# Transposes on TensorE, the bias chain amid the V tiles, and broadcast rows, routing products and filtered weights placed anew, in a two-layer transformer kernel

**Profiler page.** The page is one execution under the profiler, slowest core; times in us unless marked ns, Lnnn a source line. Parts: engine busy times, 40 slices in busy tenths (PEclk is TensorE's granted clock), DMA queues, the critical chain, the costliest instruction groups (busy, mean ns, idle before and its releaser), DMA issues.

```text
span 5093.6 us, 56340 instructions; the slowest of 8 cores (5078.2 to 5093.6 us)
## 1 busy us (share of the span) xinstructions
PE 4596.6 (90%) x20692; PEld 1766.6 (35%) x20692; DVE 2313.8 (45%) x3839; ACT 2467.9 (48%) x2843; POOL 1119.9 (22%) x1123
## 2 busy tenths in 40 slices
PE   4688787999999998999998898999999998999999
PEld 2222224444422222444443222444442222244444
DVE  4787755455112343434474554555511234343445
ACT  2466651233298887122224788233329878812221
POOL 1037742234211200023110101334321110001300
PEclk9778898999999999999999899999999999999999
DMA  8656554333133422231260211533311112132102
GB/s 180 168 166 201 181 165 154 127 108 111 43 65 67 78 79 58 89 83 28 62 190 12 69 57 61 188 112 110 110 44 30 38 51 71 42 104 65 46 34 91
DMA packets 335207, 476.00 MB, mean 93 GB/s; under 512 B 194590, under 2 KB 233696, under 8 KB 325216
## 3 DMA queue, kind: packets, MB, share of 16 engines
q1 hardware_dynamic: 307568, 431.80, 28.1%
q0 software_dynamic: 27376, 40.60, 5.1%
HBM read 383.93 MB, written 99.09 MB: 95 GB/s over the span
## 4 chain that ended last, share of the span: by engine, by line
PE 73%; DVE 11%; DMA 5%; ACT 4%; issue 3%; POOL 3%; SPq 1%; DVEq 0%; ACTq 0%; POOLq 0%
PE pall L190 73%; ACT arena L201 4%; DVE arena L217 3%; DVE arena L204 2%; DVE arena L214 2%; POOL arena L204 1%; DMA arena<-l0f_wfcT 1%; POOL arena L208 1%; DVE cols L221 1%; DMA arena<-arena 1%; DMA arena<-x_in 1%; DVE cols L537 1%; DVE cols L538 1%; SPq L233 1%; DMA arena<-l0f_w2T 1%
## 5 line engine op out<-in xcount | busy, mean ns | idle before, releaser
L190 PE MATMUL pall<-arena 128*128 128x512 bf16 (+4 forms) x20668 | 4593.1, 385 | 479.5 <-DVE arena L204 111.3
L190 PEld LDWEIGHTS pall<-arena 128*128 128x128 bf16 (+3 forms) x20668 | 1762.3, 100 | 3304.0 <-issue 1782.3
L201 ACT ACTIVATE arena<-pall,cols 128x1024 bf16<-128x1024 f32 (+3 forms) x2096 | 1969.4, 1012 | 1018.6 <-PE pall L190 1011.8
L204 DVE TENSOR_TENSOR arena<-arena 128x512 f32<-128x512 f32 (+5 forms) x980 | 659.6, 678 | 901.3 <-ACT arena L201 715.4
L201 ACT ACTIVATE arena<-pall 128x512 bf16<-128x512 f32 (+1 forms) x432 | 278.2, 644 | 1241.3 <-PE pall L190 1241.1
L204 POOL TENSOR_TENSOR arena<-arena 128x512 f32<-128x512 f32 (+1 forms) x472 | 561.1, 1190 | 865.5 <-ACT arena L201 431.8
L204 POOL TENSOR_TENSOR cols<-cols 128x1 f32<-128x1 f32 (+2 forms) x282 | 190.0, 674 | 1851.6 <-DVE cols L208 1538.8
L217 DVE COPY arena<-pall 128x512 f32<-128x512 f32 (+1 forms) x258 | 165.2, 681 | 424.7 <-PE pall L190 423.1
L217 DVE CAST arena<-pall 128x512 bf16<-128x512 f32 (+1 forms) x160 | 118.5, 741 | 447.6 <-PE pall L190 447.4
L217 POOL CAST arena<-arena 64x512 bf16<-64x512 f32 (+1 forms) x136 | 83.5, 614 | 909.7 <-DVE arena L217 848.4
L208 POOL TENSOR_SCALAR arena<-arena,cols 128x512 bf16<-128x512 f32 x128 | 227.3, 1787 | 40.5 <-DMA arena<-l0f_wfcT 19.4
(11 more groups left out here) (55 smaller groups left out, 551.5 us busy)
## 6 DMA issues: line engine op xcount, KB each, us to landing
arena<-wfc_scr SPq DMA_DIRECT2D x64, 1024.0 KB, 5.5
z_scr<-arena SPq DMA_DIRECT2D x96, 512.0 KB, 2.6
arena<-z_scr SPq DMA_DIRECT2D x96, 512.0 KB, 4.1
arena<-x_in SPq DMA_DIRECT2D x64, 512.0 KB, 5.6
arena<-l0f_wfcT SPq DMA_DIRECT2D x64, 512.0 KB, 4.9
arena<-l0f_w2T SPq DMA_DIRECT2D x64, 512.0 KB, 4.4
arena<-w_scr SPq DMA_DIRECT2D x8, 2048.0 KB, 15.0
arena<-wqf_scr SPq DMA_DIRECT2D x64, 256.0 KB, 2.6
```

Of the source, the lines that this page charges most:

```text
L190: return self.pe.put(lambda e: e.matmul(out, lhsT, rhs, start=start, stop=stop), after, signal)
L201: lambda e: e.activation(out, in_, func, bias=bias, scale=scale), after)
L204: return q.put(lambda e: e.tensor_tensor(out, a, b, op), after)
```

**Starting point.**

- median of 3 runs: 5098.64 us
- profiled execution: its time, the span of its slowest core: 5095.15 us, 5093.6 us
- TensorE busy: 4596.6 us (90%)
- VectorE, ScalarE, GpSimd busy: 2313.8, 2467.9, 1119.9 us
- TensorE idle ahead of its products: 479.5 us
- chain that ended last: TensorE, VectorE, DMA, ScalarE: 73%, 11%, 5%, 4%
- mean granted clock of TensorE: 0.955 of full speed
- mean weight load of TensorE (20668 of them, overlapping products): 100 ns
- granted clock from 160 to 200, 200 to 240, 240 to 280 us: 0.96, 0.66, 0.52
- DMA share and rate from 0 to 40, 40 to 80, 80 to 120 us: 1.02, 0.82, 0.81; 188, 155, 189 GB/s
- TensorE waits from 123 to 280 us for VectorE L204, ScalarE L201: 34.6 us, 15.4 us
- TensorE waits from 280 to 700 us for VectorE L204, L217, L214 (tiles, columns): 33.9, 22.1, 11.6 and 9.6 us

**Task.**

```python
def L0_attn(x):
    cq = gelu(x @ wq + bq)
    ckv = gelu(x @ wkv + bkv)
    q = gelu(concatenate([cq @ wqc + bqc, rope(x @ wqr + bqr)]))   # 896 + 128 columns
    k = gelu(concatenate([ckv @ wkc + bkc, rope(x @ wkr + bkr)]))
    v = ckv @ wv + bv
    return causal_softmax(q @ k.T / 8) @ v @ wo + bo               # 16 heads of 64

def absmean(W):
    gamma = mean(abs(W)) + EPS
    return sign(W / gamma) * minimum(round(abs(W / gamma)), 1.0)

def L0_ffn(x):
    return layernorm(gelu(x @ absmean(W_fc).T)) @ absmean(W_proj).T  # 1024 -> 4096 -> 1024

def L1_attn(x):   # 16 heads of 64; q and k pass through irfft(rfft(t) * sigmoid(mask_logits))
    return softmax(filtered(x @ w_q) @ filtered(x @ w_k).T / 8) @ (x @ w_v) @ w_out + b_out

def L1_ffn(x):    # q, k, v each from a depth-4 tree that routes a token to one of 16 small networks
    return softmax(fff_q(x) @ fff_k(x).T / 32) @ fff_v(x)

# x: 16 sequences of 2048 tokens, 1024 columns, float32
x = x + layernorm(L0_attn(layernorm(x)))
x = x + layernorm(L0_ffn(layernorm(x)))
x = x + layernorm(L1_attn(layernorm(x)))
x = x + layernorm(L1_ffn(layernorm(x)))
```

**Modification.** The input tiles of the first sequence are transposed by TensorE into banks 6 and 7 and copied out by ScalarE; the second sequence keeps the transposing DMA, but its loads and normalization are emitted ahead of the third score stage's end. In the first sequence the projections `wq` and `wkv` are loaded and multiplied ahead of the rotary ones. In block a the small chain that makes the softmax bias is put amid the last V tiles, which use two pairs of banks in turn. The causal masks of all but the first query block are emitted a step later, the reciprocal is cut in four, one of two output evictions goes to ScalarE in the first sequence, and the number of background steps per attention step goes from 2 to 3 (1 on the diagonal of the later query blocks). In block b the broadcast rows are loaded in the first group and summed after the first output tile, the feed-forward's second weight is loaded in smaller pieces, and the filtered query weights are prepared in the second group instead of the first. The routing products of block c wait 9 us of modelled time.

The diff, cut to its core:

```diff
         s[1].free = [e]
+        p_tok[i] = e
+        if qb == 0:
+            emit_mask(i)
+
+    def emit_mask(i):
+
+        qb, c, kt, off, last = steps[i]
         if causal and kt >= 4 * qb:
-            dd = pt[j][:, :, off:off + 128]
+            dd = pt[i % 3][:, :, off:off + 128]
             tri = dims(k.tri, [[0, 2], [1, 128]])
-            e = k.tt(k.dve, dd, dd, tri, ALU.mult, [e, k.t_tri])
-        p_tok[i] = e
+            p_tok[i] = k.tt(k.dve, dd, dd, tri, ALU.mult, [p_tok[i], k.t_tri])
 
     def emit_pv(i):
...
         par = state["npair"] % 2
         state["npair"] += 1
-        w0 = k.copy(k.dve, stg[par][:, 0:512], k.ps(k.ob[0].idx), [tok, stg_free[par]])
+        if act_copy:
+            w0 = k.activ(stg[par][:, 0:512], k.ps(k.ob[0].idx), AF.Identity,
+                         after=[tok, stg_free[par]])
+        else:
+            w0 = k.copy(k.dve, stg[par][:, 0:512], k.ps(k.ob[0].idx), [tok, stg_free[par]])
         w1 = k.copy(k.dve, stg[par][:, 512:1024], k.ps(k.ob[1].idx), [tok, stg_free[par]])
         k.ob[0].free = [w0]
...
+        if part == 0:
+            while k.zone["rec_used"]:
+                k.idle()
+            k.zone["rec_used"] = True
+
+        cols = slice(part * 128, (part + 1) * 128)
 
         def frec(e):
             with k.nc.allow_low_precision(reason="recip"):
-                return e.reciprocal(rec, sums)
+                return e.reciprocal(k.rec[0:16, cols], sums[:, cols])
         r = k.dve.put(frec, [toks, k.zone["rec"]])
+        if part < 3:
+            state["late"][4] += 1
+            return
+        state["late"] = None
         k.zone["sum"] = [r]
         k.side.add(finish(qb, r, evac))
 
     for i in range(len(steps)):
         emit_s(i)
+        if i >= 1 and steps[i - 1][0]:
+            emit_mask(i - 1)
         if i >= 2:
             emit_pv(i - 2)
         if state["late"]:
             emit_recip()
-        rs, rb = rate(steps[i][0], i)
+        rs, rb = rate(steps[i][0], i, causal and steps[i][2] >= 4 * steps[i][0])
         k.tick(0.55 + 0.55 * (512 - steps[i][3]) / 512, rs, rb)
+    emit_mask(len(steps) - 1)
     emit_pv(len(steps) - 2)
     emit_pv(len(steps) - 1)
...
     oks = []
-    yield from k.pause(2.0)
+    yield from k.pause(7.0 if qb == NQB - 1 else 2.0)
     for c in range(8):
         (b,) = yield from k.take()
...
     st["wload"] = wload
     at = A_KB[seq]
+    if seq == 0:
+
+        k.identb = k.bf(113, 128)
+        k.t_identb = k.dma(k.identb, d["c_ident"], k.landing(), q=k.gp)
+        wload("l0_wq", at["wq"], 8, 256)
+        yield
+        wload("l0_wkv", at["wkv"], 8, 256)
     wload("l0_wqr", at["wqr"], 8, 256)
-    yield
-    if seq == 0:
-        st["wstart"] = [st["x3"]]
     st["cosb"] = k.bf(at["cos"], S)
     st["sinb"] = k.bf(at["sin"], S)
     st["cos"] = k.dma(st["cosb"], d["c_cos"], land(k, "cos"), st["wstart"],
...
     st["sin"] = k.dma(st["sinb"], d["c_sin"], land(k, "sin"), st["wstart"],
                       q=k.gp)
     wload("l0_wkr", at["wkr"], 8, 256)
-    wload("l0_wq", at["wq"], 8, 256)
-    wload("l0_wkv", at["wkv"], 8, 256)
     if seq == 0:
         emit_late_consts(k)
+    else:
+        wload("l0_wq", at["wq"], 8, 256)
+        wload("l0_wkv", at["wkv"], 8, 256)
     wload("l0_wqc", at["wqc"], 2, 896)
 
...
-    xb = [k.bf(52 + 2 * i, 1024) for i in range(4)]
+
+    xb = [k.bf(kb, 1024) for kb in ((G_KB, G_KB + 2, POST_KB + 8, POST_KB + 10) if seq else
+                                    (52, 54, 56, 58))]
     xl = [land(k, f"pre{i}") for i in range(4)]
     bl = [land(k, f"preb{i}") for i in range(4)]
     nmr = k.named("a_nmr", 4)
     xfree = [[st["wstart"]] for _ in range(4)]
-    bfree = [[start] for _ in range(4)]
+    bfree = [[st["wstart"]] for _ in range(4)]
     x_tok = {}
 
...
                     after=[n, bfree[i]])
         xfree[i] = [a]
+        s["free"] = [a]
         if t + 4 < NT:
             load(t + 4)
         yield
-        w = k.dmat(k.XT[:, :, tile_rows(t)], xb[i], bl[i], [a, start])
-        bfree[i] = [w]
+        while not start and seq:
+            yield True
+        if seq == 0:
+
+            yield from k.pause(1.5)
+            b = k.bank[6 + t % 2]
+            for dc in range(8):
+                ds = slice(dc * 128, (dc + 1) * 128)
+                tok = k.tr(k.psbf(b.idx)[:, ds], xb[i][:, ds], k.identb,
+                           [a, k.t_identb, b.free] if dc == 0 else (), dc == 7)
+            w = k.activ(k.XT[:, :, tile_rows(t)], v3(k.psbf(b.idx), 8, 128), AF.Identity,
+                        after=[tok])
+            b.free = [w]
+            bfree[i] = [tok]
+        else:
+            w = k.dmat(k.XT[:, :, tile_rows(t)], xb[i], bl[i], [a, start])
+            bfree[i] = [w]
         st["xin"][t] = w
         live.remove(t)
...
         k.side.add(head)
         first = emit_a_weights(k, 0)
         next(first)
-        while k.astate["xin"][2] is None:
+        emit_biases(k)
+        while k.astate["xin"][3] is None:
             k.idle()
         next(first, None)
...
     cq = v3(k.bf(129, 2 * S), 2, S)
     ckv = v3(k.bf(137, 2 * S), 2, S)
-    state = {"n": 0, "ring": list(k.bank)}
+    state = {"n": 0, "ring": k.bank[0:6] if seq == 0 else list(k.bank)}
 
     def group(lhs, rhs, nk, after):
...
-    for nq in range(NQB):
-        while any(xin[t] is None for t in range(4 * nq, 4 * nq + 4)):
-            k.idle()
...
-            tr_done = a3
+            state["tr"] = a3
+        return tok
+
+    def content(nq, cs, xts):
         for name, bname, dst in (("l0_wq", "l0_bq", cq), ("l0_wkv", "l0_bkv", ckv)):
             wv_, wt = w[name]
...
+    for nq in range(NQB):
+        while any(xin[t] is None for t in range(4 * nq, 4 * nq + 4)):
+            k.idle()
+        cs = slice(nq * 512, (nq + 1) * 512)
+        xts = [xin[t] for t in range(4 * nq, 4 * nq + 4)]
+        for part in ((content, rotary) if seq == 0 else (rotary, content)):
+            pe_stage1 = part(nq, cs, xts)
+        tr_done = state["tr"]
         if seq == 0 and nq == 1:
             k.bg.add(emit_quant_all(k))
...
+    vslots = [(k.bank[6], k.bank[7])]
 
     def v_tile():
         t = len(vtoks)
-        s = (k.bank[6], k.bank[7])
-        ps = k.ps(6, 2)
+        s = vslots[t % len(vslots)]
+        ps = k.ps(s[0].idx, 2)
         for half in range(2):
             hs = slice(half * 512, (half + 1) * 512)
...
               dims(k.i16[0:16, :], [[0, 4], [1, 16]]), ALU.mult, [m2, k.t_i16])
+
+    vslots.append((k.bank[4], k.bank[5]))
+    while len(vtoks) < NT - 3:
+        v_tile()
     tok = k.mm(k.ps(0)[:, 0:64], k.ones[0:16, :], pr16, True, True,
                [m3, k.t_ones, k.bank[0].free], True)
     nb32 = k.named("a_nb", 32)
     m4 = k.red(nb32, k.ps(0)[:, 0:64].rearrange("p (a b) -> p a b", b=2), ALU.max, [tok])
     k.bank[0].free = [m4]
     m5 = k.tt(k.gp, nb32, nb32, dims(k.half[:, 0:1], [[0, 32]]), ALU.pow, [m4])
-
     while len(vtoks) < NT:
         tok = v_tile()
...
                    lambda qb: m6, lambda qb: qk[0], qk[1], a, finish,
-                   lambda qb, i: (1, 2))
+                   lambda qb, i, diag: (1, 1 if diag and qb else 3), act_copy=seq == 0)
     if seq == 0:
         while "qz_done" not in zone:
...
                           ALU.subtract, [tok, a, tt_, otfree[o]])
                 t1free[r] = [b]
+                if hs.start == 0:
+                    yield
             zone["qfree"][j] = [b]
             if i + 2 < 32:
...
           k.dma(m[0:33, 1:2], d["c_dftk"], k.landing())]
-    yield
+    yield from k.pause(20.0)
 
     a = k.activ(m[0:33, 0:1], m[0:33, 0:1], AF.Exp, scale=-1.0, after=lt)
...
     toks = [load(0), load(1)]
+    yield from k.pause(12.0)
     for c in range(8):
         W = Ws[c % 2]
...
 
-    def w2_load(i, after):
-        w2_toks.append(k.dma(W2[:, 8 * i:8 * i + 8, :], d["w2"][:, 8 * i:8 * i + 8, :],
-                             land(k, f"w2_{i}"), [after, zone["w2_st"]]))
-    for i in range(2):
-        w2_load(i, zone["vfree"])
+    def w2_load(i, n, after):
+        tok = k.dma(W2[:, 4 * i:4 * (i + n), :], d["w2"][:, 4 * i:4 * (i + n), :],
+                    land(k, f"w2_{i}"), [after, zone["w2_st"]])
+        w2_toks.extend([tok] * n)
+    for i in (0, 2):
+        w2_load(i, 2, zone["vfree"])
+    lo = k.f32(147, 1024)
+    bc = []
     kfree = [k.last_qk]
     xt_last_mm = None
...
-            if len(w2_toks) == 2 and not k.side.gens:
-                for i in range(2, 4):
-                    w2_load(i, [zone["vfree"], zone["o"], zone["wo"]])
+            if len(w2_toks) == 4 and not k.side.gens:
+                for nm, ap, row in (("u", ubc, 0), ("v", vbc, 1), ("l", lo, 2)):
+                    for h in range(2):
+                        src = d["uv"][32 * h + row:32 * h + row + 1, :]
+                        src = bass.AP(src.tensor, src.offset, [[0, P], [1, 512]])
+                        bc.append(k.dma(ap[:, h * 512:(h + 1) * 512], src,
```

(75 more changed lines are left out.)

**Effect.** Change in run time: -2.9%.

The changed kernel took 4945.06 and 4947.31 us where the kernel before took 5093.27 to 5098.64: a ratio of 0.9706, with a 95% interval of 0.9678 to 0.9735, or 150 us less.

The account below looks back on a forecast made before the run. TensorE was taken as the bound, busy 90% of the span, so only its idle time (479.5 us) and lowered clock could be won. Terms 18 + 22 + 16 + 18 + 4 = 78 us took 5,098.6 to 5,021 us, range 4,980 to 5,065.

Parts of the forecast that it names:

- the start of the second sequence and the later routing: Last term of the sum: these two parts of the change together were forecast to gain 4 us.
- the lowered clock: TensorE's reduced clock, named with its 479.5 us idle time as all that can be won; no separate term in the sum.
- The head: Start of the kernel, where the first product waits 58.1 us for a transposing DMA: net gain 18 us.
- the bias chain: Last V tiles of block a: second pair of banks and chain amid tiles gain 11 us per sequence, 22 in all.
- The start near 32 us: First product, after input tiles and two weights load, estimated to start near 32 us, 26 us earlier.
- The feared growth of the 8.7 us wait: Stage after the head: loads of the quantized weights still hold it back, so its 8.7 us wait may grow.
- Broadcast rows and filtered weights: Ahead of the filter's products: 15.7 us wait for a VectorE memset goes with rows loaded earlier, summed later; 16 us.
- The attention of the first sequence: Faster quantization issue, ScalarE eviction and later masks act on 77 us of TensorE waits: perhaps 18 us with the clock.
- The 9.0 us wait at the start of block b: Taken as a wait for the first filtered weights, acted on by the first-sequence attention changes; inside that term's 18 us.
- The way to slower: Denser quantization on VectorE and GpSimd delays evictions and masks over the first attention: about 5,180 us; slower by over 2%: 0.03.

**Why the prediction was wrong.**

The kernel gained 150 us where 78 were forecast, and 4945 us lies below the forecast range of 4,980 to 5,065. The direction was right; the chance of 0.73 for "within 2%" was too high. Below, the gain of a stage is read from the times at which the traces reach the same product of TensorE, as a mean of six cores.

**The main cause: block c was left out of the sum.** The forecast gave "the start of the second sequence and the later routing" 4 us together, and the reciprocal in pieces nothing. This is the term that failed. The two blocks c (the attention of the second layer, one per sequence) gained 73.9 us, half of the outcome. The kernel before with only the three pieces that act there (routing products 9 us later, the reciprocal in four pieces, a later last finish) took 5021 us instead of 5096, and gained 73.0 us in these blocks. With the routing wait alone it took 5055.7 us instead of 5100.1, so this one line is worth 44 us. The routing products had been put into TensorE's queue as soon as the transposes of their tiles had been issued, and the queue stood still until the data were there: 4.2, 4.9, 4.4 and 7.4 us in the first sequence, 24.0 us in the second. The attention's products, which were ready, lay behind them. Issued later, no routing product waits for this DMA. The transposing DMA itself takes 3.1 us (median, issue to landing) in both kernels. The Trainium skill, in "DMA: Bandwidth & Descriptors", under its rules for kernel authors, says to issue a DMA early, compute, and wait on its semaphore late; the trace agrees, as here only the place of the wait moved. The reciprocal in pieces gave 11.7 us in the blocks c when tried alone. The other 14 us of their gain came with the later last finish or with the three together; the share of each is open.

**How it could have been read.** The list of TensorE's waits of the kernel before had this line (us in total, times, longest):

```profile
PE pall L190 <- DMA arena<-arena: 106.5, 10, 58.1
```

Two of these waits, 61.6 us, lie in the first 123 us. The other 44.9 us, in eight waits, are the routing's, and the forecast never asked where they were. The measured gain of the routing wait, 44 us, is of that size.

**The clock.** The forecast named the lowered clock but put almost nothing in for it. TensorE's busy time fell by 46.8 us with 128 instructions more, a third of the whole gain. In the two blocks c 64.3 us passed at half clock before and 3.4 after, and the busy time for the same products fell by 20.7 us, the idle time by 53.1. In the first attention, on the slowest core, the granted clock went from 0.84 to 0.86, and busy time fell by 17.7 us (369.1 to 351.4) where waits fell by only 9.4 us (93.9 to 84.5).

**The head and the bias chain of the first sequence.** Forecast 18 us for the head. The start near 32 us came at 27.8. On the mean of the cores the first projection came 30.8 us earlier; behind it 6.1 us were lost again, with the transposes and two waits for weights, so the head gained 24.7. With the transposes back on the DMA the start was 44.8 us and the kernel took 4966 us, so the transposes on TensorE are worth 16 to 20 us after their own cost. The feared growth of the 8.7 us wait behind the stage didn't come: it was 5.2 us. The bias chain was forecast at 11 us per sequence. The same 34 products around it took 26.4 us before and 17.0 after in the first sequence, 26.1 and 15.2 in the second, a gain of 9.4 and 10.9 us. This step was right.

**Block a of the second sequence.** It gained 24.2 us: 10.9 by the bias chain, 13.4 in its attention. The kernel before with the reciprocal in four pieces alone gained 11.0 us in this attention (2.1 of idle time and 9.0 of busy time, with 29.2 us at half clock instead of 55.1), a term that the forecast put at nothing. The start of the second sequence, up to the bias chain, took 102.1 us in both kernels.

**Broadcast rows and filtered weights.** Forecast 16 us; measured a gain of 7.9 us in the first sequence and a loss of 9.4 us in the second. The mechanism was right. VectorE stood idle for the rows, and the memset that the filter's products need lay behind the sum in its queue:

```profile
816.44 1.23 DVE L204 TENSOR_TENSOR arena<-arena 128x1024 f32<-128x1024 f32 x1 [24.32 <-DMA arena<-uv_scr]
...
820.54 0.17 DVE L225 MEMSET arena<- 128x128 f32 x1
```

In the changed kernel TensorE's 15.7 us for this memset are gone. The Trainium skill, in "Perfetto Trace Analysis", under the tensor engine's instruction, calls VectorE's queue strictly first in, first out; the trace agrees, with the memset held behind a sum it doesn't need. But the six broadcasts now stood ahead of four pieces of the second feed-forward weight, and TensorE waited 15.0 us for these in the first sequence and 12.7 us in the second. With the weight put ahead of the rows TensorE's waits for it fell from 15.3 to 5.7 us and from 13.3 to 4.3, and the kernel took some 18 us less by the median core of a die, 13 by the slowest. The first block b then gained 16.2 us, the size of the forecast. The gain had turned into a new wait.

**The attention of the first sequence.** Forecast 18 us, measured 26.5. With the background steps back at 2 the kernel took 4958 us and the attention lost 11.2 us of its gain, so the faster issue of the quantization is the largest part known; the rest is open. The eviction on ScalarE only renamed a wait: TensorE's waits for VectorE's copies fell from 22.1 to 0.7 us and those for ScalarE rose from 2.9 to 23.0. The 9.0 us wait at the start of block b, which the forecast expected to shrink, stayed (9.8 us). The forecast called it a wait for the filtered weights; the trace names `wfc_scr`, the quantized weights of the feed-forward.

**The way to slower,** with denser quantization holding up the evictions over the whole attention, didn't happen: the attention's waits fell.

**What to carry to other kernels.**

Ask of every product that consumes a DMA in an in-order queue whether its data are there when it reaches the head, and give work that fills gaps its delay before the wait instead of behind it; one line that issued it 9 us of modelled time later was worth 44 us. Sort the total of each kind of wait by stage before you forecast: what isn't explained by the stages that you thought of is the term you are missing. When loads are moved forward, look at what stands behind them in the same queue. And compare stages over several cores: between the two slowest cores alone, the first block b seems to gain 1 us, and over six it gains 7.9.

**What the runs showed that was not expected.**

Waits taken away gave time back twice: in the blocks c (the second layer's attention) 53.1 us of idle time went, and 20.7 us of busy time for the same products, as the time at half clock fell from 64.3 to 3.4 us. One reciprocal of 16 x 512 took 3.34 us and four of 16 x 128 took 0.91 us each, slightly more in sum (3.6 us). Yet the cut alone made the kernel 20 us faster, against 8.9 us of TensorE waits that the trace puts down to the reciprocal. In the attention of block a in the second sequence the cut took 2.1 us of idle time away and 9.0 us of busy time, and the time at half clock fell from 55.1 to 29.2 us. Why so small a change in the waits moved the clock that much isn't shown. And with the DMA engines full of loads in the same order, eight transposes on TensorE and a ScalarE eviction per tile gave the first projection at 27.8 us, the transposing DMA at 44.8 us.
